# Twelve slots of a routed FFN planned from the counts of five of eight blocks, and a gate product divided between steps

## The diff under test

After five of the eight blocks a second count is taken, and a first walk (96 elements of the table instead of 312) fixes twelve slots that are full by those counts alone. The DMA queue fetches them once the rows of five blocks have landed. Norms, turns and the first up product of slots 0 to 2 stand in the steps of the last two blocks; a second walk places the remaining 27 slots from the final counts, less the tiles already taken, and stands in the VectorE program in the step of slot 0. The three gate products of a block are divided: two of them now run one step earlier, after the logits and before the rank products, and the third stays where it was. The logit product of the normalised input moves from ahead of the scan's transposes to behind the logit product of the state. The split of w1 into bf16 parts is spread otherwise over one early step, and some PSUM banks are given out anew.

```diff
+    EARLY, EARLY_BLOCKS = 12, 5
...
-        PU = [gates[0][:, k, :] for k in range(3)]
-        PY = [gates[1][:, k, 0:D] for k in range(3)]
-        PX = [T1[:, 0:P], T2[:, 0:P]]
+        COUNT = [gates[k][:, 2, 3 * BT * E:3 * BT * E + E] for k in range(2)]
+        PU = [gates[0][:, 0, :], gates[0][:, 1, :], gates[1][:, 2, :]]
+        PY = [gates[1][:, 0, 0:D], gates[1][:, 1, 0:D], gates[0][:, 2, 0:D]]
+        PX = [T2[:, 0:P], T1[:, 0:P]]
...
+            sp.wait_ge(s["early_ready"], 1)
+            next_rows = places(slot_at[0:1, 0:GROUP])
+            for q in range(2):
+                sp.wait_ge(rows_scattered[q], 16 * BT * ((EARLY_BLOCKS + 1 - q) // 2))
+            for g in range(EARLY // GROUP):
+                for m, at in enumerate(next_rows):
+                    sp.dma_start(xg[g * GROUP + m][:], rows[bass.ds(at, P), :]).then_inc(rows_loaded[g], 16)
+                if (g + 1) * GROUP < EARLY:
+                    next_rows = places(slot_at[0:1, (g + 1) * GROUP:(g + 2) * GROUP])
+
             sp.wait_ge(s["fillers_ready"], 1)
             for e, at in enumerate(places(fill_at[0:1, :])):
                 sp.dma_start(rows[bass.ds(at, P), :], filler[:]).then_inc(s["fillers_stored"], 16)
             sp.wait_ge(s["slots_ready"], 1)
-            next_rows = places(slot_at[0:1, 0:GROUP])
+            next_rows = places(slot_at[0:1, EARLY:EARLY + GROUP])
             sp.wait_ge(s["fillers_stored"], 16 * E)
             for q in range(2):
                 sp.wait_ge(rows_scattered[q], 16 * NT // 2)
 
-            for g in range(NG):
+            for g in range(EARLY // GROUP, NG):
...
+            def rstd_of_slots(g):
+                c = slice(g * GROUP, (g + 1) * GROUP)
+                wait(pool, "aggr2", g + 1)
+                pool.tensor_tensor(ve2[:, c], mv2[:, c, 1], ln_eps[:, 0:GROUP], ALU.add).then_inc(s["ve2_done"], 1)
+                wait(pool, "ve2_done", g + 1)
+                pool.tensor_tensor(rstd2[:, c], ve2[:, c], neg_half[:, 0:GROUP], ALU.pow).then_inc(s["rstd2_done"], 1)
+
             for i in STEPS:
+                if i == NB - 1:
+                    rstd_of_slots(0)
+                if i == NB:
+                    rstd_of_slots(1)
...
+            def tiles_of_counts(counts, spare, tiles):
+                after(dve.tensor_copy(n_f[:], counts[0:1, :]))
+                dve.tensor_scalar(n_up[:], n_f[:], float(spare), None, ALU.add).then_inc(s["early_read"], 1)
+                after(dve.tensor_tensor(fill_f[:], n_f[:], region_at[0:1, :], ALU.add))
+                after(dve.tensor_scalar(nt_i[:], n_up[:], 7, None, ALU.arith_shift_right))
+                after(dve.tensor_copy(tiles[:], nt_i[:]))
+
+            def walk(first, n):
+                after(dve.tensor_tensor_scan(cs[:], scan_ones[0:1, :], nt[:], 0.0, ALU.mult, ALU.add))
+                after(dve.tensor_tensor(past[:, 0:n], slots_of(cs[:], n), slot_no[:, 0:n].unsqueeze(2).to_broadcast([1, n, E]), ALU.is_le))
+                dve.tensor_reduce(e_of[:, 0:n], past[:, 0:n], AX.X, ALU.add)
+                after(dve.tensor_tensor(past_hop[:, 0:n], past[:, 0:n], slots_of(hop[:], n), ALU.mult))
+                after(dve.tensor_reduce(hops[:, 0:n], past_hop[:, 0:n], AX.X, ALU.add))
+                dve.tensor_scalar(slot_w[:, first:first + n], e_of[:, 0:n], float(E - 1), float(F), ALU.min, ALU.mult)
+
+            def plan_early():
+                dve.wait_ge(s["early_counts"], 1)
+                tiles_of_counts(COUNT[EARLY_BLOCKS % 2], 0, nt)
+                after(dve.tensor_scalar(hop[:], nt[:], -float(P), float(REGION), ALU.mult, ALU.add))
+                walk(0, EARLY)
+                after(dve.tensor_scalar(early_cs[:, 1:E + 1], cs[:], float(EARLY), None, ALU.min))
+                dve.tensor_tensor(slot_at[:, 0:EARLY], hops[:, 0:EARLY], slot_rows[:, 0:EARLY], ALU.add).then_inc(s["early_ready"], 1)
+                after(dve.tensor_tensor(taken[:, 0:E], early_cs[:, 1:E + 1], early_cs[:, 0:E], ALU.subtract))
+
+            def plan_late_a():
+                dve.wait_ge(s["n_ready"], 1)
+                tiles_of_counts(COUNT[NB % 2], P - 1, tiles_all)
+                dve.tensor_copy(fill_at[:], fill_f[:]).then_inc(s["fillers_ready"], 1)
+
+            def plan_late_b():
+                dve.tensor_scalar(first_row[:], taken[:, 0:1], float(P), None, ALU.mult)
+                dve.tensor_tensor(nt[:], tiles_all[:], taken[:, 0:E], ALU.subtract)
+                after(dve.tensor_tensor(hop[:], tiles_all[:], taken[:, 1:E + 1], ALU.subtract))
+                after(dve.tensor_scalar(hop[:], hop[:], -float(P), float(REGION), ALU.mult, ALU.add))
+                walk(EARLY, NS - EARLY)
+                after(dve.scalar_tensor_tensor(at_f[:, 0:NS - EARLY], hops[:, 0:NS - EARLY], first_row[:, 0:1], slot_rows[:, 0:NS - EARLY], ALU.add, ALU.add))
+                dve.tensor_scalar(slot_at[:, EARLY:NS], at_f[:, 0:NS - EARLY], fill_f[0:1, E - 1:E], None, ALU.min).then_inc(s["slots_ready"], 1)
+
+            def stats_of_slots(g):
+                dve.wait_ge(rows_loaded[g], 16 * GROUP)
+                for m in range(g * GROUP, (g + 1) * GROUP):
+                    ins = dve.bn_stats(st2[:, m], xg[m][:, 0:D])
+                ins.then_inc(s["stats2"], 1)
+
+            def aggregates_of_slots(g):
+                dve.wait_ge(s["stats2"], g + 1)
+                for m in range(g * GROUP, (g + 1) * GROUP):
+                    ins = dve.bn_aggr(mv2[:, m], st2[:, m])
+                ins.then_inc(s["aggr2"], 1)
+
+            def norm_of_slot(m):
+                wait(dve, "rstd2_done", m // GROUP + 1)
+                wait(dve, "xg_turned", m - 2)
+                dve.tensor_scalar(xn2[:, m % 3], xg[m][:, 0:D], mv2[:, m, 0:1], rstd2[:, m:m + 1], ALU.subtract, ALU.mult).then_inc(s["norm2"], 1)
+
+            def rest_of_slot(m):
...
+                wait(dve, "xh_done", m + 1)
+                wait(dve, "up_done", m - 2)
+                dve.tensor_tensor(xl[:, m % 3], PX[m % 2], xh[:, m % 3], ALU.subtract).then_inc(s["xl_done"], 1)
...
+                if i == EARLY_BLOCKS:
+                    plan_early()
+                if i == NB - 1:
+                    norm_of_slot(0)
                 if is_block(b := i):
                     c = slice(b * BT, (b + 1) * BT)
                     wait(dve, "hb_ready", b + 1)
                     dve.tensor_tensor(row[:, c, 0:D], x[:, c, :], T1[:].rearrange("p (t d) -> p t d", t=BT), ALU.add).then_inc(s["x2_done"], 1)
+                if i == NB - 1:
+                    norm_of_slot(1)
+                    stats_of_slots(1)
+                    rest_of_slot(0)
+                    aggregates_of_slots(1)
...
-                    wait(dve, "lg_ready", a + 1)
+                    wait(dve, "lg_x_ready", a + 1)
...
+                if i == NB - 2:
+                    stats_of_slots(0)
+                    aggregates_of_slots(0)
+                if i == NB - 1:
+                    norm_of_slot(2)
+                    rest_of_slot(1)
+
+            plan_late_a()
+            for n in range(0, NS + 4):
...
+                if is_slot(n + 3):
+                    norm_of_slot(n + 3)
+                if is_group(g := n // GROUP + 2) and n % GROUP == 0:
+                    stats_of_slots(g)
+                if is_slot(n + 2):
+                    rest_of_slot(n + 2)
+                if is_group(g) and n % GROUP == 0:
+                    aggregates_of_slots(g)
+                if n == 0:
+                    plan_late_b()
...
+            def load_channels(m):
+                pe.wait_ge(s["early_ready" if m < EARLY else "slots_ready"], 1)
+                _, found = nc.values_load_multi_w_load_instructions(
+                    slot_w[0:1, m:m + GROUP], engines=[mybir.EngineType.PE], min_val=0, max_val=(E - 1) * F,
+                    skip_runtime_bounds_check_because="VectorE clamps the expert to 0 .. E - 1")
+                first_channel[m:m + GROUP] = found
+
+            def turn_slot(m):
+                wait(pe, "norm2", m + 1)
+                wait(pe, "xl_done", m - 1)
+                pe.transpose(PX[m % 2], xn2[:, m % 3], ident[:]).then_inc(s["xg_turned"], 1)
+
+            def up_of_slot(n):
+                w = first_channel[n]
+                wait(pe, "xl_done", n + 1)
+                wait(pe, "gelu_done", n - 2)
+                for c in range(FC):
+                    o = PU[n % 3][:, c * P:(c + 1) * P]
+                    hi, lo = w1h[:, bass.ds(w + c * P, P)], w1l[:, bass.ds(w + c * P, P)]
+                    pe.matmul(o, hi, xh[:, n % 3], start=True, stop=False)
+                    pe.matmul(o, hi, xl[:, n % 3], start=False, stop=False)
+                    ins = pe.matmul(o, lo, xh[:, n % 3], start=False, stop=True)
+                ins.then_inc(s["up_done"], 1)
...
                 if is_block(b := i + 2):
                     q = b % 2
-                    if b == 0:
-                        pe.wait_ge(s["WT_sb"], 1)
-                        keep_warm(T1, KEEP_WARM[1])
```

(117 more changed lines are left out.)

36 lines of the change are left out of this document (9 added, 27 removed).

## The program it belongs to

```python
# x: (16, 256, 128); W: (3*128, 128); gate_w: (8, 128); w1: (8, 128, 512); w2: (8, 512, 128)
def _L0_attn_ref(x_t, W):
    gates = jnp.einsum('bsd,hd->bsh', x_t, W)
    f_gate, i_gate, hidden = gates[..., :H], gates[..., H:2 * H], gates[..., 2 * H:]
    diff = softplus(-f_gate) - softplus(-i_gate)
    log_f, log_i = -softplus(diff), -softplus(-diff)
    log_values = log_i + log_g(hidden)
    a_star = jnp.cumsum(log_f + EPS, axis=1)
    return jnp.exp(a_star + jax.lax.cumlogsumexp(log_values - a_star, axis=1))

def _L0_ffn_ref(x, gate_w, w1, w2):
    tokens = x.reshape(-1, d)
    expert_ids = jnp.argmax(tokens @ gate_w.T, axis=-1)
    dispatch = jax.nn.one_hot(expert_ids, 8)
    h = gelu(jnp.einsum('td,edf->etf', tokens, w1))
    return jnp.einsum('etd,te->td', jnp.einsum('etf,efd->etd', h, w2), dispatch)

x = x + _L0_attn_ref(_layernorm(x), W)
x = x + _L0_ffn_ref(_layernorm(x), gate_w, w1, w2)
```

## Where the time went without the edit

| what | value |
|---|---|
| time, median of 3 runs | 212.06 us |
| the profiled execution: its time, its span in the trace | 212.02 us, 209.9 us |
| PE (TensorE matmul) busy | 151.4 us, 72% |
| DVE (VectorE) busy | 116.8 us, 56% |
| ACT (ScalarE) busy | 92.1 us, 44% |
| POOL (GpSimd) busy | 98.2 us, 47% |
| DMA, fetch of a slot (L209), 64.5 KB | 1.9 us to landing, x39 |

### Profiler output for the unedited kernel

The page is one execution under the profiler, slowest core; times in us unless marked ns, Lnnn a source line. Parts: engine busy times, 40 slices in busy tenths (PEclk is TensorE's granted clock), DMA queues, the critical chain, the costliest instruction groups (busy, mean ns, idle before and its releaser), DMA issues. The chain is left out here.

```text
span 209.9 us, 3966 instructions
## 1 busy us (share of the span) xinstructions
PE 151.4 (72%) x1142; PEld 115.6 (55%) x1142; DVE 116.8 (56%) x429; ACT 92.1 (44%) x162; POOL 98.2 (47%) x130
## 2 busy tenths in 40 slices
PE   7985665959595959358100599899999999989800
PEld 2442344445453536358000599788888979878700
DVE  3909997777758484876821662754545555413100
ACT  2359996394959484721000242444333244413200
POOL 4624020828261515246530327566847757665530
PEclk9999785676966667655555589999999999999965
DMA  5999500101010101010152334342110101011000
GB/s 141 317 330 294 157 0 0 38 17 50 0 52 3 50 2 50 13 38 25 49 127 57 85 87 105 99 115 60 40 37 21 41 25 41 19 52 37 6 0 0
DMA packets 15779, 14.06 MB, mean 67 GB/s; under 512 B 2172, under 2 KB 12679, under 8 KB 15760
## 3 DMA queue, kind: packets, MB, share of 16 engines
q1 hardware_dynamic: 13488, 9.60, 16.9%
q0 software_dynamic: 2272, 4.22, 6.4%
HBM read 9.07 MB, written 5.20 MB: 68 GB/s over the span
## 5 line engine op out<-in xcount | busy, mean ns | idle before, releaser
L240 POOL DMA_INDIRECT rows_by_expert<-row,place x32 | 32.7, 1023 | 42.6 <-DVE place L364 35.3
L258 POOL DMA_INDIRECT out_dram<-yo,xg x39 | 38.5, 987 | 15.1 <-issue 9.0
L313 ACT ACTIVATE hid<-gates 128x512 f32<-128x512 f32 x39 | 23.3, 598 | 49.0 <-PE gates L584 37.0
L596 PE MATMUL gates<-w,hid 128*128 x312 | 41.8, 278 | 0.1
L528 PE MATMUL gates<-xnT,WT 128*128 128x512 f32 x48 | 35.0, 890 | 6.4 <-DVE sg L408 3.8
L596 PEld LDWEIGHTS gates<-w,hid 128*128 128x128 f32 x312 | 38.0, 192 | 0.3 <-issue 0.2
L582 PE MATMUL gates<-xh,w1h 128*128 128x128 bf16 x156 | 32.8, 229 | 3.9 <-DVE xl L489 2.7
L584 PE MATMUL gates<-xh,w1l 128*128 128x128 bf16 x156 | 32.4, 226 | 0.0
L583 PE MATMUL gates<-xl,w1h 128*128 128x128 bf16 x156 | 32.3, 226 | 0.0
L489 DVE TENSOR_TENSOR xl<-T,xh 128x128 bf16<-128x128 f32 x39 | 11.3, 291 | 29.6 <-ACT xh L317 26.1
L528 PEld LDWEIGHTS gates<-xnT,WT 128*128 128x128 f32 x48 | 12.3, 273 | 20.6 <-issue 15.4
(11 more groups left out here) (101 smaller groups left out, 260.9 us busy)
## 6 DMA issues: line engine op xcount, KB each, us to landing
xg<-rows_by_expert SPq DMA_DIRECT2D x39, 64.5 KB, 1.9
x<-in_L_attn_x_t_dram SPq DMA_DIRECT2D x8, 256.0 KB, 6.5
w<-in_L_ffn_w_dram SPq DMA_DIRECT2D x1, 2048.0 KB, 10.9
out_dram<-yo,xg POOLq DMA_INDIRECT x39
rows_by_expert<-filler SPq DMA_DIRECT2D x8, 64.5 KB
rows_by_expert<-row,place POOLq DMA_INDIRECT x32
W_nat<-in_L_attn_W_dram SPq DMA_DIRECT2D x1, 192.0 KB, 3.0
gw_nat<-in_L_ffn_gate_w_dram SPq DMA_DIRECT2D x1, 4.0 KB
```

Source lines behind the costliest of these rows:

```text
L240: pool.indirect_dma_start(rows, bass.IndirectOffsetOnAxis(place[:, b % 2, t:t + 1], 0), row[:, b * BT + t, :], None, bounds_check=last_row ...
L258: pool.indirect_dma_start(out_rows, bass.IndirectOffsetOnAxis(xg[n - 4][:, D:D + 1].bitcast(i32), 0), yo[r][:], None, bounds_check=last_to ...
L313: act.activation(hid[:, n % 3], PU[n % 3], ACT.Gelu).then_inc(s["gelu_done"], 1)
L596: ins = pe.matmul(PY[m % 3], hid[:, m % 3, c * P:(c + 1) * P], w2[:, bass.ds(w + c * D, D)], start=(c == 0), stop=(c == FC - 1))
```

## Timing with the edit

Run time went down by 1.9%.

The changed kernel takes 208.03 us (median of 10 runs, 205.69 to 212.02) against 211.26 us for the kernel before (median of 10 runs beside them); the ratio is 0.9809, 95% interval 0.9755 to 0.9864. It is faster, by 1.4 to 2.5%, where 195.5 us and a range of 189 to 203 us were forecast. This ratio leaves out runs more than 1.5% above the fastest of their kernel, the medians do not. Its profiled execution took 208.41 us, with a span of 206.6 us.

What follows compares the result with a forecast made beforehand. Bound first by a serial chain from last places to first up product, then by TensorE in the slots: 212 - 15 (wait) + 3 (given back) - 7 (gates) + 2.5 (first walk) = 195.5 us, range 189 to 203.

Steps and rivals of the forecast that it cites:

- The gates that move fill idle time, and the logits come one product later: Block steps: two thirds of the gates, 3.4 us, move into TensorE idle time; 1.2 us a step, 7 us over six.
- The first walk costs 2.5 us of VectorE in one step: One block step: the first walk stands on VectorE there and adds 2.5 us to the kernel.
- The twelve slots fill the wait of 16 us: Between last places and first up product: twelve slots run inside that chain, 15 us won, 3 us given back.
- The stall that the forecast named: First slots: VectorE asks for the fifth group about when the later rows land; a stall of about 2 us.
- The way to a slower kernel: Ranks wait behind moved gates, 1.5 us a step over eight steps, fetch stalls VectorE 5 us: about 215 us; slower 0.03.

## Review

### Why the prediction was wrong

**The main cause.** The change gained 3.2 us (211.26 to 208.03) and not the 16.5 forecast (212 to 195.5), mainly because it put two pieces of work on the chain of the block steps, one that the forecast priced too low and one that it left out. First, the logit product of the normalised input was moved from beside the scan to behind the logit product of the state, where VectorE waits for it, for 1.04 us a step at the upper clock, 1.85 us at the lower (0.50). With that product alone put back the kernel took 199.86 us, 8.2 us less. Second, the counts of five blocks lie in the PSUM bank of the last gate product, which therefore waited 4.88 us until VectorE came to its first walk. With the counts also copied out early the kernel took 194.70 us, 5.2 us less again; with the copy alone it was 205.76 us, 2.3 us less than the changed kernel, which its runs do not part clearly from noise. The two edits together bring 13.3 us, as much as was missing. That it is exactly as much is partly chance, as the last paragraph of this section shows: part of the error lies in the slots, where these edits do little.

The Trainium skill, page PSUM — Partial Sum Buffer, section PSUM bank collisions raise a hardware error, says that two engines may not touch one bank and the same 32 partitions at once, even in different bytes, and that the program has to order them. No run here shows a collision; what the trace shows is the price of keeping that order, the 4.88 us.

Point by point:

- *The gates that move fill idle time, and the logits come one product later: 1.2 us a step won over six steps, 7 us.* This is the step that failed first, in its second half. With the logit product in its old place, dividing the gates is worth 5.9 us by the medians and 7.0 by the ratios (205.78 us with the gates undivided, 199.86 divided; the single runs with the gates undivided spread over 4.8 us). The number of the first half was met, but by luck: 2.7 us a step were won in the three steps of the third to the fifth block, where the granted clock was 1.00 instead of 0.72 to 0.78, and 2.6 us were lost in the step after them. No run parts the clock's share from that of the filled idle time. And the delay of the logits was seen by the forecast and then folded into the 1.2 us. The step's chain runs from the scan over the logits and the choice of expert to the places, and the product that moved into it made VectorE wait 0.79 us a step for it at the upper clock and about 2.5 at the lower; before the change these waits were none and 0.82 us.

- *The first walk costs 2.5 us of VectorE in one step.* Its time on VectorE was sized well (75.96 to 78.74, 2.8 us); what it holds up was not looked for. The forecast read the walk as work on its own engine, but the diff has TensorE wait for its first instructions (`early_read`). With the counts copied early that wait fell from 4.88 to 0.97 us and the step from 13.1 to 9.9 us. From the places of the fifth block to the last ones the changed kernel took 34.26 us against 25.11: 9.15 us lost, after 4.81 us had been won up to there. The forecast had 4.5 us won over both stretches (7 for the gates less 2.5 for the walk); 4.3 us were lost.

- *The twelve slots fill the wait of 16 us: 15 us won, 3 us given back.* The wait did go, and more of it than forecast: from the last places to the first gelu it was 17.60 us and is -1.45 us. But the first six gelus took 17.69 us instead of 8.75, and the rest 2.41 us more, so 11.4 us came back, not 3. The lower clock is the smaller part: with TensorE kept busy by added products, at a clock of 1.00, the first six gelus took 13.9 us, and first to last took 85.65 us, against 87.63 in the changed kernel and 76.28 before. So about 2 of the 11.4 us go with the clock and 9.4 stay. The loss in the first slots stands beside work that VectorE does one after another in the same stretch: the routing of the last block, the tile counts, and the second walk of some 2.9 us, behind which TensorE waited 1.88 us. That this work is the reason was not tried by itself, and for the later slots no reason was looked for: this cause stays open. The stall that the forecast named, a wait of VectorE for the later rows, does not show in the trace.

- *The way to a slower kernel* named the rank products, which wait behind the moved gates. In the first three steps of the changed kernel VectorE does wait for them, by 1.27, 1.16 and 0.93 us, and yet its third places come 0.57 us earlier than before (56.14 against 56.71 us). In the steps of the sixth and the seventh block it is TensorE that waits ahead of the ranks, 2.10 us, as before the change.

- *The clock.* The forecast took products at the durations of the step that it showed. In the changed kernel the granted clock was 1.00 in the step up to 72.2 us, fell within the 4.88 us in which TensorE stood still, and was 0.50 until 117.4 us; the two halves of a gate product took 2.04 us there instead of 1.10. The Trainium skill, page TensorE: Matmul & The Clock Gate, Part 1: The HAM clock gate, says that the array's clock runs at half or full rate by how busy the engine has been; the rows agree, with 0.50, the level of 1.2 GHz, behind the idle time. Keeping TensorE busy with products nobody reads held the clock at 1.00 and took the kernel to 200.72 us. But with the order mended and no such products the clock was 0.50 all the same from 76.8 to 104 us, and the kernel took 194.70 us, against 195.82 with them. The kernel before, too, ran its last two block steps at 0.50. So a good part of what the lower clock cost was that it nearly doubled the misplaced products; by these two times little of it is left with these back in place. How much is open: in the kernel with the mended order and added products, eight of these ran at the lower clock, took 3.57 us and made their step 2.2 us longer, and a cleaner fill was not tried.

That the kernel with both edits (194.70 us) meets the forecast's 195.5 us is partly chance. In its trace the last places come 6.97 us earlier than before the change, where the forecast had 4.5, and from there to the end 8.4 us are won, where it had 12 (15 less 3). The block steps were better than forecast once mended, and the slots stayed worse.

### What to carry to other kernels

When a change reorders an engine's products, write down for each moved one what the next engine waits for ahead of it and behind it: here 1.0 to 1.9 us a step were hidden beside the scan, and the same product behind it cost 8.2 us over the kernel. A small result that shares a PSUM bank with a large product ties the two engines together, here for 4.88 us: copy it out first and use it later. And when idle time is filled, look at what runs while it is filled; here the 16 us of waiting went, and the first six gelus took twice as long in return.

### What was not expected of the hardware

The same gate products behind the same work ran at different clock levels from kernel to kernel: the four halves ahead of the ranks in the fifth block's step took 1.96 us in the changed kernel (granted clock 1.00 there), and in the run with the counts copied early, whose program is the same up to that point, 3.64 us (0.71 from 68 to 73.8 us):

```profile
69.41 3.64 PE L666 MATMUL gates<-xnT,WT 128*128 128x512 f32 x4
```

The step was 9.4 us long there instead of 8.3. So in the two profiled executions the copy's 3.2 us are only 1.65 us at the last places (104.85 against 106.50 us).
